# Causal mask of the last batch's second attention: from TensorE products to VectorE's row maximum

### Which function is being tuned?

```python
x = x + attn1(layernorm(x))                 # 32 heads of 16, grouped keys
x = x + selective_scan(ctx, layernorm(x))   # state-space block, 16 states
h = layernorm(x)
q, k = rope(h @ wq + bq), rope(h @ wk + bk)          # H = 16, HD = 128
scores = einsum('bhqd,bhkd->bhqk', q, k) / sqrt(128)
scores = where(tril(ones(512, 512)), scores, finfo(f32).min)
probs = softmax(scores)
h = h + einsum('bhqk,bhkd->bhqd', probs, v) @ wo + bo
x = x + h + moe(layernorm(h))                        # 4 experts, top 2
```

### What was edited?

Where the scan runs beside (the first three batches), nothing of the attention changes. In the last batch the four mask products of each head are left out, and VectorE runs one `tensor_tensor_reduce` per tile in place of `tensor_reduce`: it adds a mask row block (zeros, and `causb` over the last 128 columns) to the scores, writes the sum back in place in PSUM, and takes the maximum of each row into `mx2`. As this form has no negation, one small `tensor_scalar` per pair of tiles multiplies the two maxima by -1 into `nmx`, after a wait for the two reductions. The mask is made once, early in the kernel, by a memset of 384 columns and a copy of 128.

```diff
+        mx2 = sb("mx2", [P, T])
...
-        negb, _ = carve(at_hm + KC * S + S, [P], BF16)
+        negb, mask0 = carve(at_hm + KC * S + S, [P], BF16)
+        mask, _ = carve(mask0, [S], BF16)
...
                                 dst = scores_at(t)
-                                nc.tensor.matmul(dst, qr[:, h % 2, 0, P * t:P * (t + 1)],
-                                                 qr[:, h % 2, 1, 0:P * (t + 1)], start=True, stop=False)
-                                last = nc.tensor.matmul(dst[:, P * t:P * (t + 1)], identb[:], causb[:],
-                                                        start=False, stop=True)
+                                last = nc.tensor.matmul(dst, qr[:, h % 2, 0, P * t:P * (t + 1)],
+                                                        qr[:, h % 2, 1, 0:P * (t + 1)], start=True,
+                                                        stop=not scan_beside)
+                                if scan_beside:
+                                    last = nc.tensor.matmul(dst[:, P * t:P * (t + 1)], identb[:], causb[:],
+                                                            start=False, stop=True)
                             last.then_inc(*Bn.one())
...
+                    def masked_maxima(h):
+                        for u in range(2):
+                            dve.wait_ge(s_["b_full"], 2 * h + u + 1)
+                            for j in range(2):
+                                t = 2 * u + j
+                                nc.vector.tensor_tensor_reduce(scores_at(t), scores_at(t), mask[:, P * (T - 1 - t):S],
+                                                               1.0, -3.0e38, ALU.add, ALU.max,
+                                                               mx2[:, t:t + 1]).then_inc(*own.one())
+                            dve.wait_ge(*own.now())
+                            nc.vector.tensor_scalar(nmx[:, 2 * u:2 * u + 2], mx2[:, 2 * u:2 * u + 2], -1.0, None,
+                                                    ALU.mult).then_inc(s_["nmax2"], 1)
...
                     if first:
                         nc.vector.tensor_scalar(negb, identb[:], -1.0, None, ALU.mult).then_inc(s_["neg_ident"], 1)
+                        nc.vector.memset(mask[:, 0:S - P], 0.0).then_inc(*own.one())
+                        nc.vector.tensor_copy(mask[:, S - P:S], causb[:]).then_inc(*own.one())
...
                             if 1 <= s <= H2:
-                                row_maxima(s - 1)
+                                if scan_beside:
+                                    row_maxima(s - 1)
+                                else:
+                                    masked_maxima(s - 1)
```

More of the change, by code:

```diff
@@ L286, in build @@
         rcol = sb("rcol", [P, S // 32])
-        REGION = 27136
+        REGION = 27216
         region = sb("region", [P, REGION])
```

### Where does the old version spend its time?

The page is one execution under the profiler, slowest core; times in us unless marked ns, Lnnn a source line. Parts: engine busy times, 40 slices in busy tenths (PEclk is TensorE's granted clock), DMA queues, the critical chain, the costliest instruction groups (busy, mean ns, idle before and its releaser), DMA issues. The chain is left out here.

```text
span 2645.4 us, 28589 instructions
## 1 busy us (share of the span) xinstructions
PE 2228.4 (84%) x9976; PEld 1003.1 (38%) x9976; DVE 1773.0 (67%) x2613; ACT 1279.3 (48%) x2222; POOL 1017.3 (38%) x468
## 2 busy tenths in 40 slices
PE   3557657799988888899988888899988888899989
PEld 1222112455543223355543223355543223455544
DVE  5668886898874654898874654898874664544431
ACT  5445554476642554466642454466642454243421
POOL 2667872386631011387641011387642011100021
PEclk7677678899988999899998999899997999899989
DMA  5575531544424102444424102444424102423211
GB/s 192 174 212 202 176 112 33 181 141 126 128 60 80 45 12 86 133 143 126 127 63 86 45 9 85 127 142 131 127 65 90 45 17 72 123 83 100 90 60 64
DMA packets 94847, 272.06 MB, mean 103 GB/s; under 512 B 15008, under 2 KB 31904, under 8 KB 75504
## 3 DMA queue, kind: packets, MB, share of 16 engines
q1 hardware_dynamic: 69360, 186.33, 25.2%
q10 hardware_dynamic: 25344, 83.90, 9.7%
HBM read 190.35 MB, written 41.68 MB: 88 GB/s over the span
## 5 line engine op out<-in xcount | busy, mean ns | idle before, releaser
L2174 DVE TENSOR_REDUCE nm<-PS 128x1 f32<-128x512 f32 x512 | 333.3, 682 | 205.5 <-PE PS L1069 204.1
L1680 POOL TENSOR_TENSOR region<-region 128x1024 f32<-128x1024 f32 x128 | 395.8, 3093 | 72.9 <-DVE region L1864 34.5
L1669 POOL TENSOR_TENSOR ys<-ys,region 128x1024 f32<-128x1024 f32 x128 | 323.1, 2524 | 222.0 <-DVE region L1882 222.0
L1561 ACT ACTIVATE region<-PS 128x1024 f32<-128x1024 f32 x256 | 258.1, 1022 | 234.8 <-PE PS L1080 230.3
L423 PE MATMUL PS<-ht,pair 128*128 128x512 bf16 x768 | 300.7, 392 | 68.7 <-PEq L440 27.2
L424 PE MATMUL PS<-ht,pair 128*128 128x512 bf16 x768 | 300.2, 391 | 0.0
L425 PE MATMUL PS<-ht,pair 128*128 128x512 bf16 x768 | 299.9, 390 | 0.0
L1069 PE MATMUL PS<-region 96*128 96x512 bf16 x512 | 215.5, 428 | 85.6 <-DVE nm L2174 83.4
L1878 DVE TENSOR_TENSOR_SCAN region<-region 128x1024 f32<-128x1024 f32 x96 | 278.6, 2902 | 5.8 <-POOL region L1680 5.8
L1080 PE MATMUL PS<-region 99*128 99x512 bf16 x512 | 205.2, 421 | 38.4 <-ACT region L1561 36.6
L1334 ACT ACTIVATE region<-PS 128x512 f32<-128x512 f32 (+1 forms) x192 | 101.0, 526 | 236.0 <-PE PS L831 229.1
(11 more groups left out here) (227 smaller groups left out, 4202.0 us busy)
## 6 DMA issues: line engine op xcount, KB each, us to landing
pair<-pair_d SPq DMA_DIRECT2D x96, 1024.0 KB, 5.1
region<-xd_d ACTq DMA_DIRECT2D x128, 256.0 KB, 3.8
region<-region SPq DMA_DIRECT2D x256, 128.0 KB, 2.8
pair<-chunks ACTq DMA_DIRECT2D x24, 1024.0 KB, 7.7
pair_d<-pair ACTq DMA_DIRECT2D x24, 1024.0 KB, 4.8
region<-stk_d SPq DMA_DIRECT2D x120, 128.0 KB, 5.7
stk_d<-region SPq DMA_DIRECT2D x20, 384.0 KB, 3.2
xt<-x SPq DMA_DIRECT2D x4, 1024.0 KB, 5.9
```

What stands on the lines that cost most here:

```text
L1561: nc.scalar.activation(pt1[:, n % 2, q - 1:q + 1], src, ACT.Exp, scale=SCALE1).then_inc(*Bf.one())
L1669: nc.gpsimd.tensor_tensor(y, y, mem.bx[:, i % 2], ALU.add).then_inc(s_["y_acc"], 1)
L1680: nc.gpsimd.tensor_tensor(mem.bx[:, i % 2], mem.du[:, NE * u:NE * (u + 1)], mem.bb[:, s % 2].unsqueeze(1).to_broadcast([P, NE, S]), ALU.mu ...
L2174: nc.vector.tensor_reduce(nm1[:, c % 2, i:i + 1], src, AX.X, ALU.max, negate=True).then_inc(*Af.one())
```

### What were the times without the change?

| what | value |
|---|---|
| median of 3 runs | 2644.95 us |
| lowest, highest | 2644.4, 2647.83 us |
| the profiled execution's own time | 2647.14 us |
| its span in the profile | 2645.4 us |
| busy over the span: TensorE (PE) | 2228.4 us, 84% |
| VectorE (DVE) | 1773.0 us, 67% |
| ScalarE (ACT) | 1279.3 us, 48% |
| GpSimd (POOL) | 1017.3 us, 38% |
| mask products (L845) from 2290 to 2560 us | 60, recorded at 219 ns each |

### What was expected?

The prediction took TensorE to bound the last batch's second attention. From 2644.95 us it took off 6.2 us for the masks of sixteen heads and added 0.6 us of cost, giving 2639.4 us, range 2636.5 to 2643 us.

### What happened to the run time?

About level: a run takes 0.22% less time than it did.

| | before | after |
|---|---|---|
| median, all runs | 2644.55 us (22 runs) | 2638.57 us (22 runs) |
| lowest, highest | 2641.47, 2650.56 | 2634.84, 2643.98 |
| profiled execution: its own time, its span | 2647.14, 2645.4 | 2636.03, 2634.2 |
| weight loads recorded over the span | 9976 | 9912 |
| first scores of the last attention to the end | 364.1 us | 357.2 us |

The ratio of the medians is 0.9978, with a 95% interval of 0.9971 to 0.9984, that is 4.2 to 7.7 us less. The median fell by 6.0 us. Exactly the 64 weight loads of the mask products are gone.

What follows compares the result with a forecast made beforehand.

Steps and rivals of the forecast that it cites:

- TensorE sets the pace there, so its saving comes one for one: Last batch's second attention: TensorE busy 50.00 of 50.00 us, so what leaves it shortens the kernel one for one.
- The four mask products of a head cost more than their own columns, 0.39 us in all: Scores of a head 2.55 us against 2.16 us for like value products: 0.39 us a head, 6.2 us for sixteen.
- The extra is an f32 weight load that so short a product doesn't cover: Within a head's scores: a mask product doesn't hide the weight load of the f32 product behind it; part of 0.39 us.
- VectorE's new work costs nothing in the middle, as it has 4.5 us of room: VectorE's added work per head fits between the last maxima (2415.56) and the exponential (2420.08), held up by other ScalarE work.
- 0.6 us for the first head and for making the mask: Allowance of 0.6 us for added cost at the first head, where nothing hides latency yet, and for making the mask.

### Why was the prediction right, and where it was off?

The prediction was 2639.4 us, in a range of 2636.5 to 2643; measured were 2638.57 us, from 2644.55 us. The main cause is what it had named: in the last batch's second attention TensorE has no free time, and the 64 mask products, with what they left exposed, held it for 6.8 us. The traces show it where the change stands: from the first scores of that attention to the end of the kernel 364.1 us became 357.2 us. That the median came within 0.8 us of the forecast is in part luck, as two terms missed and the rest of the kernel wanders by more than that.

**TensorE sets the pace there, so its saving comes one for one.** Right. TensorE was busy 50.00 of 50.00 us at the full granted clock before the change and 49.74 us after; the distance from head to head fell by exactly what left TensorE, 0.44 or 0.39 us. VectorE's added work had no say: with the row maxima taken twice, 17 us more of VectorE in 170 us, the distances did not move.

**The four mask products of a head cost more than their own columns, 0.39 us in all.** Right in kind, a little small in size: 6.2 us were forecast, 6.8 us measured. The scores of a head fell from 2.55 to 2.16 us, as read from the trace before. What was missed is the fourth mask: where the value products, f32 as well, stood right behind it (11 of 16 heads), they took 2.21 us before the change and 2.16 after, so these heads gave back 0.44 us.

**The extra is an f32 weight load that so short a product doesn't cover.** A weight load brings in the operand that a product multiplies by, and starts while the product ahead still runs. This was a reading, and two runs and two places of the traces bear it out. Before the change the first f32 product behind a mask held TensorE for 0.485 us with 512 columns, 0.378 with 384 and 0.272 with 256, where without a mask it was 0.429, 0.322 and 0.216: 0.056 us more, whatever its columns. With masks twice as wide in three of four tiles TensorE did more work, and where the values stood right behind the scores the two still took 4.76 us together: the added 0.05 us of each mask came off the f32 products behind it. With the masks of each pair of tiles back to back the same products took 2.44 us in place of 2.55, as two of three masks had no f32 product of the scores behind them any more. A fixed price per mask product would have given scores of 2.71 us with the wide masks (2.60 measured) and 2.55 us with the paired ones. A fixed price for changing from bf16 to f32 is ruled out too: value products right behind a bf16 product of 512 columns took 2.16 us, as they did right behind the f32 scores after the change. And f32 products of only 4 columns, one behind the other with a weight load each, started 0.11 us apart at the full granted clock, so a product with an f32 weight load behind it costs at least that without any change of type, as the mask products do with 0.055 + 0.056 us. Where a bf16 product followed a mask, no extra was seen. The Trainium skill, "TensorE: Matmul & The Clock Gate", section "Weight-path perf modes — Fast Weight Load (FWL) and DoubleRow", says that the fast load of weights is on for 128 weights of any type but FP32. The traces agree with that split: a bf16 weight load is recorded at 98 ns and an f32 one at 190 ns.

**VectorE's new work costs nothing in the middle, as it has 4.5 us of room.** The outcome was right and the reason was not. The 4.5 us, from the last maxima to the first exponential, were read at one head, which has projections between its scores and its values; only 3 of the 16 heads had that much before the change, 7 had 2.0 us and 4 had 0.8. Nor was ScalarE held up by work of its own, as the prediction put it: for 3.4 of those 4.5 us it was idle, with two copies ahead of the exponential waiting for TensorE's products. After the change, at the 4 heads that had had 0.8 us, the last maxima were ready only 0.49 us before the exponential of the third tile, which needs them. What protects the time is room further on: with the maxima taken twice that exponential waited 0.99 us for VectorE, and ScalarE's next copy still ended at 2425.06 us, 1.2 us before TensorE wrote to that copy's bank again. The distance to the next instruction of the waiting engine was the wrong one to read; the one that counts is the distance to TensorE's next need.

**0.6 us for the first head and for making the mask.** Mis-sized: nothing of it is seen. The first head distance fell as the others did (10.31 to 9.92 us), and with the mask left out altogether, so that VectorE had its plain maxima back, the stretch from the first scores to the end took 357.3 us, as with the change. The copy into the mask is 0.25 us of VectorE at 79 us, early in a stage with waits. The two small misses, 0.6 us too little gained and 0.6 us of cost that wasn't there, go the same way and would make 6.8 us out of the 5.6 forecast, and yet the median fell by 6.0 us. The interval, 4.2 to 7.7 us, holds both.

**What stays open is the rest of the kernel.** The first scores of the last attention started anywhere from 2276.15 to 2282.25 us in the profiled executions of six kernels (before, after and four variants). Kernels with the same instructions up to there lay 5.1 us apart (the changed one and the one without any mask) and 4.9 us apart (the one before and the one with paired masks), and medians wandered too: the kernel with masks twice as wide took 2646.68 us against 2643.41 us of the kernel before, timed beside it, and its own stretch was only 0.2 us longer. So the median alone would not show what the change is worth; the stretch does. Between before and after most of the shift arose from 175 to 215 us, beside the first batch's scan. It goes with the granted clock there: from 175 to 195 us that was 0.74 before and 0.73 without any mask, and 0.79 to 0.82 in the other four traces, which gained 2.6 to 3.8 us on the kernel before from 175 to 215 us. Which of the two makes the other wasn't tried.

### What carries over to other kernels?

To price a short matmul, don't take its recorded duration (0.22 us) nor its own distance to the next start (0.055 us), but the time of the whole group with it against a like group without it; between f32 products the mask product (128 bf16 columns) cost 0.11 us. Before adding work to an engine off the path, follow the wait through to the engine that sets the pace, at several iterations of the pipeline and not one. Where the effect is as small as the wandering of the rest of the kernel, compare a stretch of the traces that begins where the changed stage begins.

### What did the runs show of the hardware?

- A mask product of 128 bf16 columns held TensorE for 0.055 us, one of 256 columns for 0.11 us, and behind the longer one the f32 products were 0.05 us shorter: between f32 products the added 128 columns were free.
- Two such bf16 products back to back took 0.11 us, so one bf16 weight load was covered by a product of 0.055 us, where an f32 one was not.
- f32 products of 4 columns, each with its own weight load of 128 columns, started 0.112 us apart at the full granted clock and 0.213 us apart at half of it; f32 products of 128 columns took 0.109 to 0.112 us at the full one. With a new weight load each, 4 columns cost as much as 128.
Per head the maxima kept VectorE busy for 2.33 us with the mask and the negation, against 1.72 us without (11 heads between 2310 and 2480 us), 0.6 us more.
